# The opening of a graph transformer layer in another order: keys and values ahead of the edge work

**Trace summary.** One profiled execution on the slowest core, in us unless ns is written; L12 is line 12 of the kernel. 1 busy time (PEld: TensorE's weight loads), 2 busy tenths in 40 slices (PEclk: granted clock), 3 DMA queues, 4 the chain that ended last, 5 costly groups with the idle time before them and its releaser, 6 DMA issues.

```text
span 744.9 us, 12223 instructions
## 1 busy us (share of the span) xinstructions
PE 685.0 (92%) x3930; PEld 412.5 (55%) x3931; DVE 310.1 (42%) x694; ACT 297.6 (40%) x433; POOL 172.5 (23%) x206
## 2 busy tenths in 40 slices
PE   0599999997999899999999799999999899999993
PEld 0377676674555466666665445555555444555551
DVE  6798647446556445334314694212113432111110
ACT  4376665420556455455442424321004453222220
POOL 2000000049000011111111213223003555555441
PEclk9889999998999999999999999999999999999997
DMA  9211000001535122010010333105113885666652
GB/s 250 74 58 58 2 1 1 1 15 54 172 113 170 57 85 85 30 53 29 27 55 29 113 113 103 44 25 179 48 48 108 272 258 120 136 127 127 128 100 39
DMA packets 17597, 65.29 MB, mean 88 GB/s; under 512 B 2329, under 2 KB 2669, under 8 KB 13593
## 3 DMA queue, kind: packets, MB, share of 16 engines
q1 hardware_dynamic: 6911, 35.38, 14.2%
q0 software_dynamic: 7776, 21.24, 13.4%
q10 hardware_dynamic: 2874, 8.20, 3.3%
HBM read 49.79 MB, written 15.02 MB: 87 GB/s over the span
## 4 chain that ended last, share of the span: by engine, by line
PE 51%; issue 18%; DMA 12%; DVE 9%; POOL 4%; ACT 4%; POOLq 0%; DVEq 0%; SPq 0%; ACTq 0%
PE ps L1293 38%; DMA out<-y,scur 9%; PE ps L1433 5%; PE ps L1378 4%; POOL he L383 2%; DVE wslots L765 2%; PE ps L1573 2%; ACT wslots L457 2%; PE ps L1318 1%; DMA stage<-weights 1%; POOL x_sb L369 1%; DMA hid<-he 1%; PE ps L1589 1%; DVE st L802 1%; ACT y L735 1%
## 5 line engine op out<-in xcount | busy, mean ns | idle before, releaser
L1293 PE MATMUL ps<-wslots,heT 128*128 x648 | 145.0, 381 | 3.0 <-issue 1.1
L1293 PE MATMUL ps<-fT,wslots 128*128 128x417 f16 (+1 forms) x576 | 104.7, 343 | 5.7 <-DVE h_s L1213 5.7
L1293 PE MATMUL ps<-wslots,fT 128*125 128x512 f16 x480 | 108.6, 384 | 0.5 <-DVE fT L1055 0.3
L1293 PEld LDWEIGHTS ps<-wslots,heT 128*128 128x128 f16 x648 | 63.1, 98 | 74.3 <-issue 5.1
L765 DVE SCALAR_TENSOR_TENSOR wslots<-stage,wslots 128x2048 f16<-128x2048 f32 (+1 forms) x31 | 72.0, 2331 | 52.9 <-ACT wslots L457 52.7
L1293 PEld LDWEIGHTS ps<-fT,wslots 128*128 128x128 f16 x576 | 55.9, 98 | 53.4 <-DVE h_s L1213 7.9
L1293 PEld LDWEIGHTS ps<-wslots,fT 128*125 (+1 forms) x480 | 65.1, 138 | 36.6 <-issue 1.4
L1293 PE MATMUL ps<-wslots,xnT 128*125 128x512 f16 x240 | 59.9, 402 | 13.5 <-DVE wslots L765 12.4
L383 POOL TENSOR_TENSOR he<-h,he 125x512 f16<-125x512 f32 x20 | 23.1, 1155 | 181.6 <-ACT he L629 181.6
L1263 DVE COPY heT<-ps 128x1024 f16<-128x1024 f16 x27 | 18.6, 690 | 104.0 <-PE ps L1573 104.0
L457 ACT ACTIVATE wslots<-stage 128x2048 f16<-128x2048 f32 (+1 forms) x31 | 58.6, 1904 | 7.4 <-DMA stage<-weights 5.4
(11 more groups left out here) (235 smaller groups left out, 871.1 us busy)
## 6 DMA issues: line engine op xcount, KB each, us to landing
stage<-weights SPq DMA_DIRECT2D x31, 1024.0 KB, 4.9
hid<-he ACTq DMA_DIRECT2D x10, 500.0 KB
out<-acc ACTq DMA_DIRECT2D x10, 250.0 KB
x_sb<-x SPq DMA_DIRECT2D x2, 896.0 KB
x_sb<-x SPq DMA_DIRECT2D x1, 448.0 KB
got<-hid,gcur POOLq DMA_INDIRECT x27, 4.8
out<-y,scur POOLq DMA_INDIRECT x27, 4.9
out<-pad ACTq DMA_DIRECT2D x1, 256.0 KB, 2.0
```

The costliest lines, as they stand in the source:

```text
L1293: ins = pe.matmul(out_ap, left(lh, k), right(rh, k), start=start and k + lh + rh == 0, stop=stop and k == blocks - 1 and lh == 1)
```

**Timings so far.**

- median of three runs: 744.18 us (743.3 to 747.38)
- the profiled execution: 746.69 us, span 744.9 us, mean granted clock 0.975
- PE busy: 685.0 us (92% of the span)
- DVE, ACT, POOL busy: 310.1, 297.6, 172.5 us
- first product of the edge matrix with xn (end of the stage the change acts in): starts at 152.33 us
- chain that ended last: PE 51%, issue 18%, DMA 12%, DVE 9%, POOL 4%, ACT 4%

**Task.**

```python
# 1250 nodes of 512 features, 21250 edges sorted by dst (self loops among them)
xn = layernorm(x)                                   # the first norm, no scale or bias
agg = segment_sum(xn[src], dst)                     # one 1250x1250 matrix of edge counts times xn
gnn = relu((xn + agg) @ W1 + b1) @ W2 + b2
Q, K, V = elu(xn @ Wq.T) + 1, elu(xn @ Wk.T) + 1, xn @ Wv.T   # 8 heads of 64
mix = Q (K^T V) / (Q . sum(K) + 1e-6)               # linear attention, K^T V summed over the nodes
x = x + gnn + mix
x = x + shared_ffn(layernorm(x)) + routed_experts(layernorm(x))   # 8 experts, 2 for a node
```

**Change tried.** The loads are put in the order x tiles 0 and 1, W_K, W_V, x tiles 2 to 4, the edge lists, x tiles 5 to 9. W_K is split in two halves, ahead of the first root on ACT, and `keys(0)` waits for the first half only. Thirty matmuls of ones run on PE ahead of everything (`warm`). The norm is done in three batches, tiles 0 and 1, 2 to 4, 5 to 9. The chunk search (`bounds`, `ranges`, `tables`) and the split of the edge numbers come after the first keys and values; the latter moves from DVE to POOL. The first pair of the edge matrix is built after `values(2)` and `state(1)`, and the 25 pairs are dealt to the tiles as 0, 0, 1, 2, 3, 3, 3, 4, 4, 5 (before: pairs 0 and 1 with tile 0, then 3 and 2 by turns). `bounds` and `ranges` hold the DVE lines that stood at the head of the program before; the bodies of `scales`, `tables` and `edges` are as they were.

```diff
+        PAIRS_BY = [0, 0, 0, 1, 3, 6, 9, 12, 16, 20, PAIRS]
         def pairs_of(t):
-            return range(5 * t // 2, 5 * (t + 1) // 2)
+            return range(PAIRS_BY[t], PAIRS_BY[t + 1])
...
             sp.dma_start(x_sb[112:P, 0:2, :], xv[112:P, 0:2]).then_inc(x0_in, 16)
+            sp.dma_start(stage[:, 0, :], d["weights"][0]).then_inc(wk_in, 16)
+            sp.dma_start(stage[:, 1, :], d["weights"][1]).then_inc(wv_in, 16)
+            sp.dma_start(x_sb[0:112, 2:5, :], xv[0:112, 2:5]).then_inc(xa_in, 16)
+            sp.dma_start(x_sb[112:P, 2:5, :], xv[112:P, 2:5]).then_inc(xa_in, 16)
             sp.dma_start(dst2[:, :, :], d["dst_rows"]).then_inc(rows_in, 16)
             sp.dma_start(dsti[:, :], d["dst_cols"]).then_inc(edge_in, 16)
             sp.dma_start(srci[:, :], d["src_cols"]).then_inc(edge_in, 16)
-            sp.dma_start(stage[:, 0, :], d["weights"][0]).then_inc(stage_in, 16)
-            sp.dma_start(x_sb[0:112, 2:6, :], xv[0:112, 2:6]).then_inc(xa_in, 16)
-            sp.dma_start(x_sb[112:P, 2:6, :], xv[112:P, 2:6]).then_inc(xa_in, 16)
-            sp.dma_start(x_sb[0:112, 6:T, :], xv[0:112, 6:T]).then_inc(xb_in, 16)
-            sp.dma_start(x_sb[112:P, 6:T, :], xv[112:P, 6:T]).then_inc(xb_in, 16)
-            sp.wait_ge(stage_in, 16)
-            sp.dma_start(stage[:, 1, :], d["weights"][1]).then_inc(stage_in, 16)
+            sp.dma_start(x_sb[0:112, 5:T, :], xv[0:112, 5:T]).then_inc(xb_in, 16)
+            sp.dma_start(x_sb[112:P, 5:T, :], xv[112:P, 5:T]).then_inc(xb_in, 16)
...
-            with sp.Fori(2, N_UNITS) as u:
-                sp.wait_ge(stage_in, 16 * u)
+            sp.wait_ge(w_lo, 1)
+            sp.dma_start(stage[:, 0, :], d["weights"][2]).then_inc(stage_in, 16)
+            with sp.Fori(3, N_UNITS) as u:
+                sp.wait_ge(stage_in, 16 * u - 32)
...
+            at = slice(LEAD, LEAD + CHUNKS)
+            pool.wait_ge(edges_f, 2)
+            pool.tensor_scalar(whole[:, 0, :], srcf[:, :], 1.0 / P, 0.5 / P - 0.5, ALU.mult, ALU.add).then_inc(part_ok, 1)
+            pool.wait_ge(part_ok, 1)
+            pool.tensor_scalar(whole[:, 1, :], whole[:, 0, :], ROUND, None, ALU.add).then_inc(part_ok, 1)
+            pool.wait_ge(part_ok, 2)
+            pool.tensor_scalar(whole[:, 0, :], whole[:, 1, :], -ROUND, None, ALU.add).then_inc(part_ok, 1)
+            pool.wait_ge(part_ok, 3)
+            pool.tensor_scalar(whole[:, 1, :], whole[:, 0, :], float(-P), None, ALU.mult).then_inc(part_ok, 1)
+            pool.wait_ge(part_ok, 4)
+            pool.tensor_tensor(src_in[:, at], whole[:, 1, :], srcf[:, :], ALU.add).then_inc(cols_ok, 1)
+            pool.tensor_scalar(dstf[:, :], dstf[:, :], float(T), None, ALU.mult).then_inc(part_ok, 1)
+            pool.wait_ge(part_ok, 5)
+            pool.tensor_tensor(key[:, at], dstf[:, :], whole[:, 0, :], ALU.add).then_inc(cols_ok, 1)
...
+            def first_hi():
+                act.wait_ge(wk_in, 16)
+                for n, done in enumerate((wk_hi, w_hi)):
+                    part = slice(n * UNIT // 2, (n + 1) * UNIT // 2)
+                    act.activation(wslots[:, SLOT_WK, 0, part], stage[:, 0, part], ACT.Copy, scale=S_W).then_inc(done, 1)
+            def edge_numbers():
+                act.wait_ge(edge_in, 32)
+                act.activation(dstf[:, :], dsti[:, :], ACT.Copy).then_inc(edges_f, 1)
+                act.activation(srcf[:, :], srci[:, :], ACT.Copy).then_inc(edges_f, 1)
             def normal(t):
                 b = t % 2
+                if t in (0, 2, 5):
+                    act.wait_ge(scale_ok, (0, 2, 5).index(t) + 1)
...
+            def roots(n, lo, hi):
+                act.wait_ge(var_ok, n + 1)
+                act.wait_ge(root_ok, n + 1)
+                act.activation(r1[:, 1, lo:hi], r1[:, 0, lo:hi], ACT.Sqrt).then_inc(root_ok, 1)
+            act.wait_ge(const_ok, 2)
+            act.activation(r1[:, 1, 0:1], ones[0:P, 0:1], ACT.Sqrt).then_inc(root_ok, 1)
+            first_hi()
             roots(0, 0, 2)
             normal(0)
-            split_hi(*first_units[0])
             normal(1)
             node_columns(0)
+            split_hi(*first_units[1])
             node_columns(1)
-            roots(1, 2, T)
+            roots(1, 2, 5)
             normal(2)
-            split_hi(*first_units[1])
             keys(0)
-            adjacency(0)
+            normal(3)
             keys(1)
-            adjacency(1)
             values(0)
-            for t in range(1, T):
+            edge_numbers()
+            node_columns(2)
+            values(1)
+            roots(2, 5, T)
+            for t in range(2, T):
                 pair = pairs_of(t)
                 if t < T - 1:
                     node_columns(t + 1)
                 if t < T - 2:
                     normal(t + 2)
                 adjacency(pair[0])
-                if t >= 2:
-                    keys(t)
+                keys(t)
                 if t in Q_MID:
                     queries(Q_MID[t])
-                adjacency(pair[1])
+                for p in pair[1:2]:
+                    adjacency(p)
                 values(t)
                 if t in Q_END:
                     queries(Q_END[t])
-                if t % 2:
-                    adjacency(pair[2])
-                if t == 1:
+                for p in pair[2:]:
+                    adjacency(p)
+                if t == 2:
                     split_hi(*first_units[2])
...
+                dve.wait_ge((wk_hi, w_hi)[n], 1)
+                part = slice(n * UNIT // 2, (n + 1) * UNIT // 2)
+                dve.scalar_tensor_tensor(out=wslots[:, SLOT_WK, 1, part], in0=stage[:, 0, part], scalar=S_W,
+                                         in1=wslots[:, SLOT_WK, 0, part], op0=ALU.mult, op1=ALU.subtract)\
+                   .then_inc((wk_lo, w_lo)[n], 1)
...
+            dve.wait_ge(x0_in, 32)
+            link(spreads(0, 2))
+            scales(0, 0, 2)
+            first_lo(0)
             low(0)
-            edge_columns()
-            tables()
-            split_lo(*first_units[0])
+            first_lo(1)
             low(1)
-            edges(0)
             dve.wait_ge(xa_in, 32)
-            spreads(2, 6)
-            edges(1)
-            dve.wait_ge(xb_in, 32)
-            link(spreads(6, T))
-            variances(2, T)
-            scales(1, 2, T)
+            link(spreads(2, 5))
+            scales(1, 2, 5)
             split_lo(*first_units[1])
             low(2)
-            for t in range(1, T):
+            bounds()
+            keys(0)
+            low(3)
+            ranges()
+            keys(1)
+            tables()
+            dve.wait_ge(xb_in, 32)
+            link(spreads(5, T))
+            scales(2, 5, T)
+            dve.wait_ge(cols_ok, 2)
+            for t in range(2, T):
                 pair = pairs_of(t)
                 for k, p in enumerate(pair):
                     edges(p)
                     if k == 0:
-                        keys(t - 1)
+                        if t >= 3:
+                            keys(t - 1)
                         if t - 1 in Q_MID:
                             queries(Q_MID[t - 1])
                         if t - 1 in Q_END:
                             queries(Q_END[t - 1])
-                if t == 2:
+                if t == 3:
                     split_lo(*first_units[2])
                 if t < T - 2:
...
-            def product(out_ap, left, right, blocks, start=True, stop=True, before_last=None):
...
+                    if before_half and k == blocks // 2:
+                        pe.wait_ge(*before_half)
...
+            def warm(n):
+                pe.wait_ge(const_ok, 2)
+                rows = ones[:, :].rearrange("p (r c) -> p r c", r=1).broadcast_to((128, 4, 128))
+                for _ in range(n):
+                    pe.matmul(ps[:, 4, :], ones[:, :], rows, start=True, stop=True)
+            def chunk_rows():
+                pe.wait_ge(diag_ok, 1)
+                pe.matmul(ps[0:NT, 0, 0:4 * HALF], ones[0:HALF, 0:NT], diag[:, :, :], start=True, stop=True)\
+                  .then_inc(rows_ps, 1)
+            def tile_ranges():
+                pe.wait_ge(range_ok, 1)
+                pe.matmul(ps[0:1, 1, 0:NT], rs16[:, 0:1], ident[0:NT, 0:NT], start=True, stop=True)
+                pe.matmul(ps[0:1, 1, NT:2 * NT], rs16[:, 1:2], ident[0:NT, 0:NT], start=True, stop=True)\
+                  .then_inc(tab_ps, 1)
...
+                    pe.wait_ge(wk_lo, 1)
                 product(ps[0:P, K_BANK[t], :], lambda h, k: xnT[:, h, k, t * P:(t + 1) * P],
-                        lambda h, k: weight(SLOT_WK, h, k), KB).then_inc(k_ps, 1)
+                        lambda h, k: weight(SLOT_WK, h, k), KB,
+                        before_half=None if t else (w_lo, U_WK + 1)).then_inc(k_ps, 1)
...
             pe.sem_inc(hot_used, RING)
+            warm(30)
+            pe.wait_ge(const_ok, 18)
             node_columns(0)
             keys(0)
             node_columns(1)
```

(83 more changed lines are left out.)

**After the run.** The edit cost 1.0% of the run time.

| | before | after |
|---|---|---|
| median | 745.78 us (743.3 to 748.15, 4 runs) | 753.9 us (753.73 to 756.1, 4 runs) |
| span of the profiled execution | 744.9 us | 752.2 us |
| first product of the edge matrix with xn | 152.33 us | 159.38 us |
| from there to the end | 592.6 us | 592.8 us |

The ratio is 1.0102, interval 1.007 to 1.0134: slower by 1%, against a forecast of 745 us (738.5 to 750). The span grew by 7.3 us, and 7.05 of it stand in the stage that was reordered.

A forecast was written before the change was run, and what follows sets the result against it. The prediction took PE's work in the opening as the only gain: about 0.6 us ahead at 53 us, less about 1 us for DVE-paced pairs and 0.5 us for the clock, so about 1 us more: 745 us, 738.5 to 750.

The forecast's parts named there:

- The change pays only by what PE gets done in the opening: PE, never idle from 40 to 152.33 us, can gain only in the first 40 us, where it idles 25.3 us.
- nothing changes behind the stage: After the reordered stage, which ended at 152.33 us before, the kernel was claimed to run unchanged.
- The two waits for weight splits: PE's opening: waits of 5.39 and 7.03 us for a weight split were claimed as won.
- keys(0) near 16 us: PE's opening: the first keys product was estimated to start near 16 us in the new order.
- the two products at the lower clock: PE's opening: two products taking 4.45 and 5.38 us, where one takes 2.78 later, were claimed as won.
- keys and values had been expected through near 40: PE's opening: keys and values of tiles 0 to 2 done near 40 us, with gaps of 1 to 4 us.
- A hole of 8 us ahead of the first pair, near 49 us: PE idles about 8 us while DVE works a serial list; hidden, up to 8 us are won: 737 us.
- The balance of work at 53 us: PE's work to 53 us: six products for four, extra state and two turns, three to four pairs fewer; 0.6 us ahead.
- What follows the hole costs 1.5 us: After the hole: pairs at DVE's pace cost about 1 us, a lowered clock on average 0.5 us.
- That it ends clearly slower would come most likely from the clock: keys(0) and work after the hole at low clock, 2.6 us each: near 750 us; slower by over 0.5% had chance 0.27.

**Why the prediction missed.**

What the change was about is the opening of the kernel: keys and values of the first tiles ahead of the matrix of edge counts. It made the kernel slower by 1.0% (ratio 1.0102, 745.78 to 753.9 us), where 745 us were forecast, between 738.5 and 750.

**The main cause** is that PE ran out of work before the first pair of the edge matrix. It stood idle for 8.40 us, from 44.0 to 52.45 us, while DVE did the rest of the tables of the chunk search, the statistics and scales of tiles 5 to 9 and the first one-hots, in this order. With the statistics alone moved into an earlier idle time of DVE the hole was 3.33 us and the ratio 1.0025; with the chunk search moved into idle times it was 1.55 us and the ratio 0.999 (0.9964 to 1.0017). The idle time of PE from its first product to the end of the stage went from 8.12 to 15.30 us; with 1.51 us more busy and a start 1.64 us earlier that is the 7.05 us by which the stage ended later. Behind the stage both kernels took the same (592.6 and 592.8 us).

Point by point:

- *The change pays only by what PE gets done in the opening, since PE is never idle later.* Right: from 62.19 us on PE was idle for only 0.55 us in the whole stage, and with the chunk search moved the late dealing of the pairs stayed and the stage still ended 2.8 us ahead of the kernel before. That nothing changes behind the stage was right too.
- *The two waits for weight splits (12.4 us) go.* As waits for a split they did: 0.69 us was left. But PE then waited 5.36 us for the first normalised tile, so `keys(0)` started only 1.6 us earlier, and the rest of the gain went into other waits, above all the hole.
- *keys(0) near 16 us, and the two products at the lower clock won back.* Half wrong. It started at 17.26 us, 1.6 us earlier than before, and ran at the lower clock again: 5.24 us for twelve matmuls that take 2.80 later. PE had done 8.58 us of matmuls of ones, but then stood idle for 5.36 us and 1.10 us more before the product. From `keys(0)` on the stretches at the lower clock cost about as much in both kernels: 4.5 us before (1.65 and 2.58 in two products, 0.28 in a turn), 4.2 us after (2.44 in one product, 1.00 in pair 0, 0.40 and 0.37 in the turn and the pair behind it). The forecast had named the two products as a win, so this was a term at fault too. Late and slow together, `keys(0)` ended 3.7 us later than forecast, and PE came to its hole at 44.0 us where keys and values had been expected through near 40.
- *The first root.* The forecast had no term for it. ACT came to the root at 11.40 us, where the variances had been ready since 6.6, because the split of W_K stands ahead of it:

```profile
6.43 0.17 DVE L847 TENSOR_SCALAR r<-mv 125x2 f32<-125x2 f32 x1
9.50 2.00 ACT L487 ACTIVATE wslots<-stage 128x1024 f16<-128x1024 f32 x2 [7.19 <-DMA stage<-weights]
11.40 0.19 ACT L557 ACTIVATE r<-r 125x2 f32<-125x2 f32 x1
```

With root and first tile put first, `keys(0)` started at 12.15 us, at 2.80 us for the product, and the stage ended 4.7 us earlier (ratio 1.004).
- *A hole of 8 us ahead of the first pair, near 49 us.* The hole was right in cause and size (8.40 us), its place was not: 52.45 us. The late and slow `keys(0)` shifted the chain, and the 1.54 us without a counted instruction at the start of DVE's loop had no term.
- ***The balance of work at 53 us is the step that failed.*** The forecast set what PE had done by then in the new order against the kernel before: six products for four, one state and two column turns more, three to four pairs fewer, "about 0.6 us ahead". At 53 us PE had six products for 4.5 (+4.0 us at 2.65 each), one more state (+1.0), as many column turns and not two more, and a quarter of a pair for six (-6.6 at 1.14 each): about 1.6 us behind. The six pairs of the kernel before:

```profile
27.55 1.28 PE L1378 MATMUL ps<-hot_key,hot_row 128*128 128x250 f16 x8
28.73 1.28 PE L1378 MATMUL ps<-hot_key,hot_row 128*128 128x250 f16 x8
42.96 1.27 PE L1378 MATMUL ps<-hot_key,hot_row 128*128 128x250 f16 x8
44.12 1.28 PE L1378 MATMUL ps<-hot_key,hot_row 128*128 128x250 f16 x8
47.92 1.28 PE L1378 MATMUL ps<-hot_key,hot_row 128*128 128x250 f16 x8
50.51 1.28 PE L1378 MATMUL ps<-hot_key,hot_row 128*128 128x250 f16 x8
```

The sum was wrong in itself too: at these prices the forecast's own counts give about 3.2 us ahead and not 0.6 (5.3 for two products, 1.0 for the state, 0.9 for two turns, less 4.0 for three and a half pairs). The pairs were its largest miscount: almost six fewer, not three to four.
- *What follows the hole costs 1.5 us.* Mis-sized as well: about 4 us. By 62.19 us PE was about 5.7 us behind (two pairs for eight, seven products for about 6.5). To the end of the stage about 1.3 us more were lost, of which 0.55 were idle time; with the 1.6 us at 53 us that makes the 7 us of the stage. The pairs came one at a time at DVE's pace, pair 0 at the lower clock, and `keys(3)` waited 1.31 us for the exponential of tile 2, which ACT could do only behind the copy of pair 0, with a load of its table for 1.28 us ahead of it, as the root of the third batch had put another table in (a load of 1.28 us at 36.55 us):

```profile
54.82 0.60 ACT L549 ACTIVATE adjT<-ps 125x500 f16<-125x500 f32 x1 [5.46 <-PE ps L1429]
55.32 0.59 ACT L520 ACTIVATE ekey<-ps 125x512 f32<-125x512 f32 x1
55.79 0.60 ACT L521 ACTIVATE kbuf<-ps 125x512 f32<-125x512 f32 x1
56.40 1.28 ACT L523 ACT_TABLE_LOAD   x1
57.69 0.63 ACT L523 ACTIVATE ekey<-ekey 125x512 f32<-125x512 f32 x1
```

The Trainium skill, "ScalarE activation tables: per-element evaluation and per-set limits", section "What a function is on this engine", puts two functions of different sets one table load of 1283 ns apart; the row shows 1.28 us. How much of the 1% this load is was not tried by itself.

- *That it ends clearly slower would come most likely from the clock, with keys(0) and the work after the hole at the lower one.* Both did run at the lower clock, but no more was lost to it than in the kernel before, so this does not explain the slowdown. With the hole filled by 34 matmuls of ones, pair 0 took 1.30 us for 2.30 and the stage ended 1.1 us earlier; the kernel took 753.74 us, no measurable gain. The Trainium skill, "TensorE: Matmul & The Clock Gate", section "HAM oscillation — how this bites in real kernels", tells of stretches that start at the lower clock after each wait for data. The trace agrees for the hole of 8.40 us (2.30 us for pair 0 behind it); after a hole of 3.33 us pair 0 took 1.30 us and only a later product, 4.46 us for 2.77, was slow.

What stays open: with the hole closed to 1.55 us the stage ended 2.8 us earlier than in the kernel before, but the time was level (0.999, 0.9964 to 1.0017). From the end of the stage to the end of the kernel the profiled executions took 592.6 to 595.4 us in the different kernels, so 1 or 2 us can't be told from this spread. With the statistics and the first root moved together the stage ended at 150.55 us and the ratio was 0.9996 (0.9972 to 1.002). That keys and values first can be faster than the kernel before is therefore not shown. Part of what the earlier root gives was lost in both kernels that have it: `values(0)` waited 3.5 and 3.7 us for the split of W_V, which on DVE stands behind the statistics, root and scales of tiles 2 to 4. A kernel that mends this too was not run.

**What to carry to other kernels.**

When work is brought forward, ask what the engine that sets the pace does when the forwarded work is done: here six products ran out 8.4 us before the next input was ready, and a list of small steps on another engine (12 us from the tables to the end of the first one-hots) stood in one piece in front of it, though that engine had idled 4.7 and 4.4 us earlier. A term for a hole must be followed until the engine is busy for good, since what was put off comes back at the pace of its producer and of the engine between. And look at what shares an engine's queue: a root of 0.2 us, and the first tile with it, behind the split of a weight that had not landed delayed the whole opening by 4.7 us.

**What the runs showed of the hardware.**

- Matmuls of ones ahead of the work kept the clock up only where they reached nearly to it. With 5.36 and 1.10 us idle behind them the first product took 5.24 us; with the root and first tile put first, the idle times were 0.16 and 1.38 us around a turn of 0.60 us, and the product took 2.80 us.
- The granted clock of 40 to 60 us was 0.74 with the hole of 8.4 us; with the hole filled it was 1.00, with pair 0 at 1.30 us. A hole of 3.33 us left pair 0 at 1.30 us in one kernel, and one of 3.34 us brought it to 2.30 us in another, so the length of the hole alone does not tell. In the first of these the product that followed 5 us later took 4.46 us for 2.77, so the fall of the clock came later there and was not absent.
